# Shift rows by one full-width transpose, and another order of the first batch's projection

## The diff under test

1. The shift. The split parts of half a group's maxima lie as `[head, part, tile]` columns in one bf16 tile of 128 columns (48 used, the rest cleared once), so that one 128-column transpose replaces four 12-column ones. The copy out is 48 x 128 in place of 12 x 512, and four transfers (one per head, three rows each) replace three (one per part).
2. The first batch is projected by two head groups over all tokens at a time, v last. The stores of q and k are three separate ones by part, each with a semaphore of its own, for all batches. The stacks of groups 0 and 1 are loaded after the first two groups are stored.
3. The weights block issues its loads in another order with four semaphores in place of one, also loads the first `x_t` tiles, and fills the -1 rows of the k stacks on ACT.

```diff
+SHIFTS = 3 * HG * HT
...
             @block.sync
...
                 for c in range(KC):
-                    rows = slice(c * P, (c + 1) * P)
...
+                    sp.dma_start(qkv_raw[:, c, :], A["W_qkv"][rows[c], :]).then_inc(loaded_qkv, 16)
+                sp.dma_start(u_qkv[:], A["u_qkv"].partition_broadcast(P)).then_inc(loaded_qkv, 16)
...
+                for h in range(2):
+                    load_x_t(sp, A, T, 0, h)
...
+            @block.scalar
+            def _(act):
+                act.wait_ge(ones_ready, 1)
+                for i in range(STACKS):
+                    nc.scalar.activation(T["k_stack"][i][ROWS:STACK, :, :],
+                                         W["ones_b"][ROWS:STACK, 0:1].unsqueeze(2).to_broadcast([3, HG, N]),
+                                         ACT.Copy, scale=-1.0).then_inc(stacks_filled, 1)
+                act.wait_ge(stacks_filled, STACKS)
...
+def first_project(fills):
+
+
+    def ev(kind, x, h, needs=None):
+        return Event(kind, 0, x, h, needs=needs)
+
+    out = []
+    for h in range(2):
+        jobs = [Event("p_qk", 0, x, h, 0.95, fills) for x in range(2 * NG)]
+        for x, pe in enumerate(jobs):
+            out += [pe, ev("p_hi", x, h, pe), ev("p_left", x, h, pe)]
+            if x:
+                out += [ev("p_mid", x - 1, h, jobs[x - 1]), ev("p_lo", x - 1, h)]
+        out += [ev("p_store_qk", 0, h), ev("p_mid", x, h, pe), ev("p_lo", x, h)]
+        out += [ev("p_store_qk", part, h) for part in (1, 2)]
+        if h == 0:
+            out.append(Event("begin", -1))
+    for h in range(2):
+        for t in range(HT):
+            pe = Event("p_v", 0, t, h, 0.95, fills)
+            out += [pe, ev("p_v_copy", t, h, pe)]
+        out += [ev("p_store_v", 0, h, pe), Event("p_load", 1, 0, h, needs=pe)]
+    return out + [ev("first_values", 0, 0)]
...
-    segments = [(0, weave([], project_script(0, ALL_BANKS)))]
+    segments = [(0, first_project(ALL_BANKS))]
...
                     if e.kind == "begin":
                         if u == -1:
-                            sp.wait_ge(p_stored, 2 * p_stores)
+                            for part in range(3):
+                                sp.wait_ge(qk_stored[part], 16)
                             for g in range(2):
-                                load_group(g, it)
+                                load_stacks(sp, S, T, 0, g)
...
-                        for part in range(3):
-                            sp.dma_start(stack[ROWS + part:ROWS + part + 1, :, x * HALF:(x + 1) * HALF],
-                                         shift_t[x][part:3 * HG:3, :]).then_inc(shift_loaded[x], 16)
+                        for head in range(HG):
+                            sp.dma_start(stack[ROWS:STACK, head, x * HALF:(x + 1) * HALF],
+                                         shift_t[x][3 * HT * head:3 * HT * (head + 1), :]).then_inc(shift_loaded[x], 16)
...
-                        for t in range(HT):
-                            last = nc.tensor.transpose(into[:].bitcast(BF16)[0:3 * HG, t * P:(t + 1) * P],
-                                                       shift[:, x * HT + t, :, :].rearrange("p h k -> p (h k)"),
-                                                       W["ident_b"][:])
-                        last.then_inc(full, 1)
+                        nc.tensor.transpose(into[:].bitcast(BF16)[:, 0:P], shift[:, x, :], W["ident_b"][:]
+                                            ).then_inc(full, 1)
...
                     if e.kind == "p_hi":
                         if x == 0:
 
-                            wait_past(act, p_stored, p_stores * n)
+                            wait_past(act, qk_stored[0], 16 * n)
...
-                for i in range(STACKS):
-                    nc.scalar.activation(k_stack[i][ROWS:STACK, :, :],
-                                         W["ones_b"][ROWS:STACK, 0:1].unsqueeze(2).to_broadcast([3, HG, N]),
-                                         ACT.Copy, scale=-1.0).then_inc(k_ones_ready, 1)
...
-                        nc.vector.tensor_copy(shift_t[x][:], bank[job.bank][:].bitcast(BF16)[0:3 * HG, 0:HALF]
+                        nc.vector.tensor_copy(shift_t[x][:], bank[job.bank][:].bitcast(BF16)[0:SHIFTS, 0:P]
                                               ).then_inc(free[job.bank], 1)
```

More of the change, by code:

```diff
@@ L68, in wait_past, with weights_block @@
         eng.wait_ge(sem, value)
-def weights_block(nc, mem, W, A):
+def weights_block(nc, mem, W, T, A):
     with ExitStack() as ctx:
@@ L96, in weights_block @@
         ffn_ps = m.ps("ffn_ps", [P, KC, D])
-        loaded = m.sem("w_loaded")
+        loaded_qkv = m.sem("w_loaded_qkv")
+        loaded_ffn = m.sem("w_loaded_ffn")
+        loaded_proj = m.sem("w_loaded_proj")
+        loaded_bias = m.sem("w_loaded_bias")
+        ones_ready = m.sem("w_ones_ready")
+        stacks_filled = m.sem("w_stacks_filled")
         const_step = m.sem("w_const_step")
@@ L106, in weights_block @@
         root_ready = m.sem("w_root_ready")
-        loads = 13
         with nc.Block() as block:
@@ L111, in _ @@
             def _(sp):
+                rows = [slice(c * P, (c + 1) * P) for c in range(KC)]
                 for c in range(KC):
-                    rows = slice(c * P, (c + 1) * P)
[L114 to L117, removed]
@@ L118, in _ @@
-                sp.dma_start(u_proj[:], A["u_proj"].partition_broadcast(P)).then_inc(loaded, 16)
-                for i, name in enumerate(("sigma_qkv", "sigma_proj", "input_scale", "weight_scale")):
-                    sp.dma_start(scal[:, i:i + 1], A[name].partition_broadcast(P)).then_inc(loaded, 16)
-                sp.dma_start(W["bias"][:], A["bias"].partition_broadcast(P)).then_inc(loaded, 16)
+                    sp.dma_start(qkv_raw[:, c, :], A["W_qkv"][rows[c], :]).then_inc(loaded_qkv, 16)
@@ new lines, in _ @@
+                sp.dma_start(u_qkv[:], A["u_qkv"].partition_broadcast(P)).then_inc(loaded_qkv, 16)
+                for c in range(KC):
+                    sp.dma_start(ffn_raw[:, c, :], A["weight"][rows[c], :]).then_inc(loaded_ffn, 16)
+                for i, name in enumerate(("sigma_qkv", "sigma_proj", "input_scale", "weight_scale")):
+                    sp.dma_start(scal[:, i:i + 1], A[name].partition_broadcast(P)).then_inc(loaded_ffn, 16)
+                for c in range(KC):
+                    sp.dma_start(proj_raw[:, c, :], A["W_proj"][rows[c], :]).then_inc(loaded_proj, 16)
@@ new lines, in _ @@
+                sp.dma_start(u_proj[:], A["u_proj"].partition_broadcast(P)).then_inc(loaded_proj, 16)
+                for h in range(2):
+                    load_x_t(sp, A, T, 0, h)
+                sp.dma_start(W["bias"][:], A["bias"].partition_broadcast(P)).then_inc(loaded_bias, 16)
+                sp.wait_ge(loaded_bias, 16)
+            @block.scalar
[6 more added lines that the diff above has]
+                act.wait_ge(stacks_filled, STACKS)
@@ L123, in _ @@
             @block.gpsimd
             def _(pool):
+                pool.memset(W["ones_b"][:], 1.0).then_inc(ones_ready, 1)
                 pool.memset(W["ident"][:], 0.0).then_inc(const_step, 1)
@@ L139, in _ @@
                 pool.memset(W["eps"][:], EPS)
-                pool.memset(W["ones_b"][:], 1.0)
                 pool.wait_ge(ratio_ready, 1)
@@ L148, in _ @@
                 pe.wait_ge(consts, 1)
-                pe.wait_ge(loaded, 16 * loads)
+                pe.wait_ge(loaded_ffn, 16 * 6)
                 for o in range(KC):
@@ L161, in _ @@
                                          start=c == 0, stop=c == KC - 1)
+                pe.wait_ge(wu_ready, 2)
                 for c in range(KC):
@@ L180, in _ @@
                 nc.vector.memset(ones[:], 1.0)
-                dve.wait_ge(loaded, 16 * loads)
-                for i, (raw, u, n) in enumerate(((qkv_raw, u_qkv, 3 * D), (proj_raw, u_proj, D))):
+                for i, (raw, u, n, loaded) in enumerate(((qkv_raw, u_qkv, 3 * D, loaded_qkv),
+                                                         (proj_raw, u_proj, D, loaded_proj))):
+                    dve.wait_ge(loaded, 16 * 3)
                     for c in range(KC):
@@ L186, in _ @@
                             op0=ALU.mult, op1=ALU.add, accum_out=wu[:, i, c:c + 1]))
-                for i in range(2):
+                    if i == 1:
+                        nc.vector.tensor_tensor(wu_sq[:], wu[:], wu[:], ALU.mult)
                     for c in range(KC):
-                        nc.vector.tensor_copy(wu_wide[:, i, c, :], wu[:, i, c:c + 1].to_broadcast([P, P]))
-                nc.vector.tensor_tensor(wu_sq[:], wu[:], wu[:], ALU.mult).then_inc(wu_ready, 1)
+                        last = nc.vector.tensor_copy(wu_wide[:, i, c, :], wu[:, i, c:c + 1].to_broadcast([P, P]))
+                    last.then_inc(wu_ready, 1)
                 dve.wait_ge(ffn_t_ready, 1)
@@ L320, in attention_jobs @@
     out[0].first = out[MAXIMA_LATE].first = True
-    out.insert(MAXIMA_LATE + 6, Event("shift", 1, 1, 0, 0.3, M_BANK))
```

(90 more changed lines are left out.)

## The program it belongs to

```python
W_n  = sigma_param / sigma * W                       # spectral norm: v = W u / |W u|, u2 = W^T v / |W^T v|, sigma = v W u2
q, k, v = split(batch @ Wqkv_n)                      # (16, 1024, 768), 16 heads of 16
att  = softmax(where(causal, q @ k.T * 16**-0.5, big_neg))
x    = layernorm(batch + (att @ v) @ Wproj_n)
x_dq = fp8_e4m3(clip(x / input_scale, -448, 448)) * input_scale
x    = layernorm(x + x_dq @ (weight_fp8 * weight_scale).T + bias)
```

## The kernel as it stood

| | |
|---|---|
| measured time, median of 3 | 2564.51 us |
| profiled execution's own time | 2567.55 us |
| its span | 2565.8 us |
| PE busy | 2385.4 us (93%) |
| DVE busy | 1973.0 us (77%) |
| ACT busy | 1812.0 us (71%) |
| POOL busy | 1148.0 us (45%) |
| granted TensorE clock, mean | 0.973 of full speed |

### One profiled run, no edit

How to read it: one execution, slowest core, us unless ns; L and a number is a source line. 1 busy time by engine, 2 the same in 40 slices (tenths; PEclk the granted TensorE clock), 3 DMA queues, 4 the chain that set the end, 5 groups by cost and what they waited for, 6 DMA issues and landing times.

```text
span 2565.8 us, 50342 instructions
## 1 busy us (share of the span) xinstructions
PE 2385.4 (93%) x15892; PEld 1124.3 (44%) x15892; DVE 1973.0 (77%) x6695; ACT 1812.0 (71%) x4228; POOL 1148.0 (45%) x1938
## 2 busy tenths in 40 slices
PE   4599999999999999999999999999999999998983
PEld 3344444444444444444444444444444444433332
DVE  2477778888888888888888888887888888887842
ACT  3176677777777777777777777777777777767662
POOL 1123344444455444444544444455444445534353
PEclk8799999999999999999999999999999999999996
DMA  2555454546555554555455456545554555444311
GB/s 88 128 116 121 114 123 103 126 108 149 119 127 122 117 116 113 140 129 126 115 129 117 110 128 134 126 122 129 119 104 125 130 133 117 111 101 87 80 48 38
DMA packets 219225, 294.20 MB, mean 115 GB/s; under 512 B 64720, under 2 KB 165328, under 8 KB 206672
## 3 DMA queue, kind: packets, MB, share of 16 engines
q1 hardware_dynamic: 218960, 290.98, 49.8%
HBM read 186.52 MB, written 84.93 MB: 106 GB/s over the span
## 4 chain that ended last, share of the span: by engine, by line
PE 67%; DVE 9%; ACT 9%; DMA 4%; issue 4%; POOL 3%; SPq 1%; ACTq 0%; DVEq 0%; POOLq 0%
PE a_pv L861 17%; PE a_s L842 17%; PE a_bank L874 15%; PE a_bank L892 7%; PE a_bank L897 4%; ACT a_probs L946 4%; PE a_bank L906 4%; PE a_bank L924 3%; DVE p_left L1049 3%; DMA a_sums<-a_out_t 2%; DVE a_masked L1019 2%; DVE a_row_part L1024 2%; ACT p_parts L957 2%; ACT f_y L990 1%; PE a_bank L883 1%
## 5 line engine op out<-in xcount | busy, mean ns | idle before, releaser
L946 ACT ACTIVATE a_probs<-a_s 128x512 f32<-128x512 f32 (+3 forms) x3072 | 1387.6, 493 | 425.7 <-PE a_s L842 404.6
L1019 DVE CUSTOM_DVE_ANT_0 a_masked<-a_bank,w_causal 128x128 f32<-128x128 f32 (+3 forms) x2048 | 908.8, 484 | 155.5 <-PE a_bank L874 153.5
L842 PE MATMUL a_s<-a_q,a_k 99*128 99x512 bf16 (+3 forms) x3072 | 987.4, 332 | 33.0 <-ACT a_probs L946 25.1
L874 PE MATMUL a_bank<-a_k,a_q 96*128 96x512 bf16 (+3 forms) x3072 | 828.2, 329 | 46.0 <-DMA a_q<-scratch_qk 20.8
L1024 DVE TENSOR_REDUCE a_row_part<-a_bank 128x1 f32<-128x512 f32 x1024 | 666.1, 681 | 121.9 <-PE a_bank L874 118.6
L861 PE MATMUL a_pv<-a_probs,a_v 128*32 128x512 f32 (+3 forms) x6144 | 659.5, 501 | 7.4 <-POOL a_probs L1116 7.1
L1116 POOL TENSOR_SCALAR_AFFINE_SELECT a_probs<-a_probs 128x512 f32<-128x512 f32 x512 | 327.7, 640 | 750.2 <-ACT a_probs L946 749.3
L842 PEld LDWEIGHTS a_s<-a_q,a_k 99*128 99x128 bf16 x3072 | 288.7, 97 | 689.3 <-ACT a_probs L946 495.3
L874 PEld LDWEIGHTS a_bank<-a_k,a_q 96*128 96x128 bf16 x3072 | 289.8, 99 | 262.6 <-issue 28.1
L892 PE MATMUL a_bank<-p_xt,w_qk 128*128 128x256 f32 x1024 | 275.4, 394 | 32.2 <-DVE p_left L1049 18.1
L1148 POOL TENSOR_TENSOR p_parts<-p_left,p_parts 128x256 bf16<-128x256 f32 x256 | 176.8, 691 | 258.1 <-ACT p_parts L961 258.1
(11 more groups left out here) (87 smaller groups left out, 1677.2 us busy)
## 6 DMA issues: line engine op xcount, KB each, us to landing
scratch_qk<-p_parts SPq DMA_DIRECT2D x96, 512.0 KB, 4.1
a_inv_wide<-scratch_inv SPq DMA_DIRECT2D x512, 64.0 KB, 2.1
a_k<-scratch_qk SPq DMA_DIRECT2D x64, 384.0 KB, 5.6
a_q<-scratch_qk SPq DMA_DIRECT2D x64, 384.0 KB, 7.1
p_xt<-batch_transposed SPq DMA_DIRECT2D x32, 512.0 KB, 6.0
scratch_v<-p_v SPq DMA_DIRECT2D x32, 512.0 KB, 3.5
a_k<-scratch_qk SPq DMA_DIRECT2D x64, 256.0 KB, 7.7
a_q<-scratch_qk SPq DMA_DIRECT2D x64, 256.0 KB, 8.2
```

The lines of the kernel that those rows point to most:

```text
L842: nc.tensor.matmul(s_ps[(HG * s + h) % S_BANKS][:, 0:cols], k_stack[buf][0:STACK, h, kt * P:(kt + 1) * P], q_stack[buf][0:STACK, h, first: ...
L874: last = nc.tensor.matmul(into[:, i * n:(i + 1) * n], q_stack[buf][0:ROWS, h0 + i, qt * P:(qt + 1) * P], k_stack[buf][0:ROWS, h0 + i, k0:k ...
L946: nc.scalar.activation(probs[s % PROBS][:, h, 0:cols], s_ps[(HG * s + h) % S_BANKS][:, 0:cols], ACT.Exp, scale=SCALE).then_inc(exp_done, 1)
L1019: last = nc.vector.tensor_tensor_reduce(out=masked[job.bank][:, i * cols:(i + 1) * cols], in0=from_bank[:, i * cols:(i + 1) * cols], in1=W ...
```

## On the chip

Change in run time: +0.35%.

The change made the kernel slower: 2572.64 us, median of 12 runs (2569.04 to 2579.61), against 2564.07 us for the kernel before (12 runs). The ratio is 1.0035, 95% interval 1.0023 to 1.0047, that is 9 us longer. The profiled execution after has a span of 2572.5 us.

What follows compares the result with a forecast made beforehand. It took the chain of waits to bound the first 90 us and PE the rest; 26 us from the start-up and 18 us from the transposes, together 44 us off 2564.5, gave 2521 us, range 2503 to 2541.

Steps and rivals of the forecast that it cites:

- The start-up: Before the first maxima: untangling the chain of waits saves about 26 us, so the first maxima begin near 64 us.
- the filling of the -1 rows of the k stacks: Start-up, on ACT: the fill goes under the weights block, taking 10.6 us off the path.
- From there to the maxima: Start-up: the 6.23 us store and 9.05 us load run beside the projection's second half, together 15.3 us saved.
- The return of time: Start-up: first v store queues behind stack loads and last v jobs hold the maxima's banks, giving back 3 us.
- The transposes: Steady state, PE: one transpose for four saves 0.23 us at 128 shifts, 29 us at most; 18 us counted.
- The slack of the shift: Steady state: the fourth transfer per shift has slack, as the shift is made well ahead of its scores.
- The other side: 256-byte rows and finer stores land late; scores wait 0.5 us more at 128 places, 64 us; 2585 us; slower 0.02.

## Afterwards

### Why the prediction was wrong

**The main cause.** The change sends the shift (the row maxima that the scores need) of each half group in four transfers in place of three, on the queue of the one engine that issues all transfers, SP, in order. The fourth one makes the shift land after its scores are due in every other group. With the fourth head's transfer left out of the changed kernel, all else kept, it took 2542.76 us, 0.9894 of the kernel before; with it, 1.0035. By these ratios this transfer costs about 36 us. Cutting one of the three transfers of the kernel before in two, with the same bytes and nothing else touched, made it 15 us slower (1.0058, interval 1.0043 to 1.0073).

**The start-up: predicted 26 us less, right in the total and partly by luck.** With the new start-up and the old shift the kernel took 2537.98 us, 0.9893 of before (0.9877 to 0.9910), 27 us less. But the first maxima started at 69.17 us there, and at 67.01 us in the changed kernel, in place of 89.70 us; predicted was 64 us. So 20.5 us were gained up to that point, and some 6 us more in the first six groups behind it, which the sum did not have. Its parts were off as well. ACT's first copy out of the projection came 13.0 us earlier in the changed kernel (26.90 in place of 39.89 us), where the sum had 10.6 us for the filling of the -1 rows of the k stacks. From there to the maxima it was 40.1 us in place of 49.8 us, 9.7 us less, where the sum had 15.3 us. The return of time was foreseen in kind, at 3 us, and came out larger: PE (TensorE) stood for 16.55 us before the maxima, behind v copies that waited for the first v store. The split stores cost nothing that is seen.

**The transposes: predicted 18 us less, about half of that came.** The prediction took 0.33 us of PE for the four and 0.1 us for the single one, so 0.23 us saved at each of 128 shifts. Counted to the start of PE's next matmul, the four took 0.32 us at 95 of the 128 places in the trace before, and 0.37 us on average. The single one took 0.06 us at 68 places in the trace after and 0.22 us at 24. At 28 places it took 0.48 us, as the four did at 29 (at one of them the trace shows 0.25 us of waiting for DVE). Its average is 0.22 us. That is 0.15 us saved at a shift, 19 us in all. Two rows of PE of the kernel after show a short one:

```profile
761.89 0.22 PE L944 MATMUL a_bank<-w_ident_b,a_shift 128*128 128x128 bf16 x1
761.95 0.38 PE L936 MATMUL a_bank<-a_k,a_q 96*128 96x512 bf16 x1
```

In the steady state it came: from one group's shift transposes to the next, the periods in which nothing waits for the shift got 0.34 us shorter, for two shifts. In the time of the kernel less is left: with three transfers and the same planned cost in both, the old shift took 0.9927 of before (0.9913 to 0.9942) and the new one 0.9894 (0.9875 to 0.9914), 8 us less, with intervals that just touch. The Trainium skill, "TensorE: Matmul & The Clock Gate", section "Back-to-back issue gap", gives about 81 ns for each 128-column matmul in a sustained stream. The four transposes agree with it (0.32 us).

**The slack of the shift: the step that failed.** The prediction said that the fourth transfer has slack, "as the shift is made well ahead of its scores", and read no row for that. The rows were there. In the trace before, the transposes start at 756.40 us, three transfers hold SP from 757.63 us for 1.86 us, the last is issued 1.28 us behind the first and lands 1.67 us later, near 760.58 us, and the scores start at 760.98 us: a slack of 0.4 us. It is so in every other group; in the groups between, the slack is 1.6 us. Each transfer of the new shape holds SP for 0.70 to 0.82 us (before: 1.86 us for three), so the last one is issued 2.36 us behind the first, and the shift lands 1.06 us later than it did, counted from its transposes. Where the slack was 0.4 us the scores now wait 0.65 us; where it was 1.6 us they do not wait. The two kinds of group show it: the periods with little slack grew by 1.08 us (37.0 to 38.05 us), the others shrank by 0.34 us. Over the span the waits of the scores for the shift went from 4.0 to 40.9 us (a weight load and its matmul counted apart; the matmuls' own part is 15.2 us). The queue also pushes back what stands behind the shift: copies on ACT into `a_out_t` waited 31.2 us for the moves out of it, 2.0 us before. How the 36 us divide between these two was not measured. In all, 128 shifts took SP for about 1.2 us more each, 150 us. On average a group of 37 us has room for that; the one place in every second group has not.

**The other side was named but with the wrong culprit and too small a chance.** The prediction's case for slower was that the 256-byte rows and the finer stores land late and each shift costs 0.5 us. The late landing is what happened, in about half the groups. The rows are not the main reason: with three transfers of the same 256-byte rows 7.6 us of waits at the weight loads remained of 25.6, and the time was 27 us below before. The stores are not either: with them and the old shift the kernel was 27 us faster. The prediction gave this case 2 in 100, and it counted nothing of SP's time.

**The planned cost: a term that the sum lacked.** Halving the cost that the scheduler assumes for a shift moves some maxima jobs by a place or two. With the old shift it cost 9 us (0.9927 against 0.9893), with the new one 14 us (1.0035 against 0.9982). In the traces with the old shift it lies in the fourth to sixth group periods (115.6 against 111.7 us) and in the last six (218.5 against 213.6 us). Through which wait it acts was not settled.

**The sum as measured**, in ratios to the kernel before: start-up and stores 0.9893 (-27 us); planned cost 0.15, 0.9927 (+9); the full-width transpose and the 256-byte rows with three transfers, 0.9894 (-8); the fourth transfer, 1.0035 (+36). Together +9 us. The step with three transfers leaves out the fourth head's rows, so the +36 us is the price of that transfer as it stands last in each shift. The 9 and the 8 us are steps between intervals that nearly touch or just do, and are known less well than the other two.

The Trainium skill's page "DMA: Bandwidth & Descriptors" says in "Rules for kernel authors" to join many small transfers into one, and that spreading transfers over issuing engines only saves the issue time of their sequencers. The first half fits this case: the same bytes in four transfers in place of three cost 15 us. No run here tried a second issuing engine; the trace says that the issue time is what was short.

### What to carry to other kernels

Before adding a transfer to a queue that serves many things in order, read for that one path the distance between the landing of the last transfer and its reader; here it was 0.4 us in every second group, while the queue held SP for some 1,360 of 2,566 us. Look at more than one place, since the slack of neighbouring groups was four times that. A saving on the busiest engine (0.15 us at a shift here) is not to be traded for a longer wait on the path that feeds it. And a constant that only the scheduler reads is a change of its own, to be timed apart.

### What the runs showed of the hardware

Issuing one small transfer held SP for 0.58 to 0.71 us, and the bytes do not set that time: 584 ns (median of 384) for 4 rows of 1,024 bytes, 711 ns (median of 512) for 12 rows of 256 bytes, which is 3 KB against 4, and 507 ns (median of 96, kernel before) for the stores of q and k of 512 KB each. Whether it is the number of rows or their layout was not tested. The rows of the shift transfers, of before and then after (ns min/median/max, first and last start):

```profile
L751 SPq DMA_DIRECT2D a_q<-a_shift_t x384: 570/584/1321, 124.3 to 2468.1; - x192
```

```profile
L812 SPq DMA_DIRECT2D a_q<-a_shift_t x512: 697/711/1326, 97.2 to 2475.6; - x171
```

From the issue of the last transfer to its landing the chain of waits has 1.75 us for the rows of 256 bytes and 1.67 us for those of 1,024 bytes; without the issue itself, that is about 1.05 and 1.1 us. So the new rows do not land later once they are issued. The Trainium skill, "DMA: Bandwidth & Descriptors", section "Anatomy of one DMA — SWDGE (gpsimd) path", puts most of a fixed cost of about 2 us into the completion and some 50 ns into the dispatch; that is for transfers issued from GpSimd. The runs here show only transfers issued from SP. Their sum, 1.75 us, is near the page's, but it is divided otherwise: SP is held for over ten times the page's dispatch, and that was the part that cost the time.
